# Mixing steps put in another order, and the tail's two rounds of gathers issued in a row

### What is the reference?

```python
x = x + xattn(layernorm(x), ctx)      # 16 heads, 257 keys
# RWKV mixing on xl = layernorm(x), in 64 sequences of 32
h = rmsnorm(xl, ln1_w); sh = shift(h)
k, v, r = mix_k(h, sh) @ W_key, mix_v(h, sh) @ W_value, sigmoid(mix_r(h, sh) @ W_recept)
y = xl + (r * wkv_scan(k, v, -exp(time_decay), time_first)) @ W_out
h = rmsnorm(y, ln2_w); sh = shift(h)
k2 = square(relu(mix_k2(h, sh) @ W_key2))            # 256 -> 1024
x = x + y + sigmoid(mix_r2(h, sh) @ W_recept2) * (k2 @ W_value2)
# experts on f = layernorm(x): 8 of them, two chosen for each row
gate = softmax(f @ w_gate.T); top_k(gate, 2)
x = x + sum over the two of gate_e * (gelu(f @ W1[e] + b1[e]) @ W2[e] + b2[e])
```

### Which lines change?

In the channel mixing, PE takes the receptance rows one tile at a time between the key products instead of all four after the third; ACT takes their tanh after the key loop, and for the last chunk inside it. W_out moves from after the third tile of value rows to after the second. ACT rounds the second half of the product for W_out ahead of the next chunk's high halves. DVE computes the gates of a chunk earlier in a step. In step 3 the first scatters go ahead of the remainders, and two of chunk 1's scatters into step 3 and two ahead of step 4's loop. In step 4 the third norm and the router product go ahead of the key loop, and DVE makes expert 7's float16 weights, which POOL made. In the tail POOL issues both rounds of gathers before it adds the first; the weighting of round 0 moves from POOL to ACT.

```diff
@@ -399,6 +399,8 @@
                 if tm:
                     euv_of(s, 1)
                 if s < NC:
+                    if s == NC - 1:
+                        scatter(0, 0)
                     if cm:
                         k2_lo_of(range(3))
                     if tm:
@@ -407,30 +409,38 @@
                         k2_lo_of(range(3, FC))
                     if nx:
                         first_rs(s + 1)
-                    if s >= 3:
-                        scatter(s - 3, 0)
                     if tm:
                         rw_lo_of(1)
-                    if s >= 3:
-                        scatter(s - 3, 1)
+                    if s == NC - 1:
+                        scatter(0, 1)
                     if tm:
                         pool.wait_ge(y_var, s + 1)
                         g.tensor_tensor(rs2, ve2, neghalf[:, 0:CT], ALU.pow).then_inc(y_rs, 1)
                     if nx:
                         euv_of(s + 1, 0)
+                    if s == NC - 1:
+                        third_rs()
                     if tm:
                         pool.wait_ge(h2_t, s + 1)
                         difference(d2T, h2T).then_inc(d2_t, 1)
-                    if cm:
+                    if cm and s < NC - 1:
                         third_rs()
+                    if s == NC - 1:
+                        scatter_tile(1, 0, 0)
+                        scatter_tile(1, 0, 1)
                 elif s == NC:
-                    pool.wait_ge(h2_n, NC)
-                    split_w1(NE - 1)
+                    scatter_tile(1, 0, 2)
+                    scatter_tile(1, 0, 3)
                     for f in range(FC):
                         k2_lo_of([f])
-                        scatter_tile(1, f // CT, f % CT)
+                        if f < CT:
+                            scatter_tile(1, 1, f)
+                    pool.wait_ge(w1_ready, 1)
+                    load_w1(NE - 2)
+                    pool.wait_ge(w2_ready, 1)
+                    load_w2(NE - 2)
+                    scatter(2, 0)
                     third_rs()
-                    scatter(2, 0)
                     scatter(2, 1)
                 else:
                     for a in range(NC - 1):
@@ -438,10 +448,9 @@
                         pool.sem_inc(chunks_in, 1)
                     scatter(NC - 1, 0)
                     scatter(NC - 1, 1)
-                    pool.wait_ge(back_ready, 1)
-                    split_w2(NE - 1)
                     pool.wait_ge(routed_sent[NC - 1], 2 * CT * 16)
                     pool.sem_inc(chunks_in, 1)
+                    pool.wait_ge(back_ready, 1)
 
             euv_of(0, 0)
             chunk_steps(step)
@@ -532,6 +541,21 @@
                     chunk = gate[:, r * CT:(r + 1) * CT]
                     a.activation(chunk, chunk, ACT.Exp).then_inc(sm_exp, 1)
 
+                def routed_columns():
+                    third_norm()
+                    act.wait_ge(x3_ps, r + 1)
+                    for k in range(KC):
+                        ins = a.activation(x3T[:, k], PS[:, 2 + k], ACT.Copy)
+                    ins.then_inc(x3_out, 1)
+
+                def channel_gates():
+                    for p in range(2):
+                        act.wait_ge(r2_ps, c * 2 + p + 1)
+                        a.activation(r2N[:, 2 * p:2 * p + 2], PS[:, 2 + p].rearrange("p (a n) -> p a n", a=2), ACT.Tanh,
+                                     scale=0.5 / WS).then_inc(r2_out, 1)
+
+                if s == NC:
+                    routed_columns()
                 if cm:
                     for m in range(2):
                         for k in range(KC):
@@ -540,30 +564,27 @@
                 if tm and cm:
                     value_out(s, 1)
                     gate_out(s, 1)
-                if rt:
-                    third_norm()
-                    act.wait_ge(x3_ps, r + 1)
-                    for k in range(KC):
-                        ins = a.activation(x3T[:, k], PS[:, 2 + k], ACT.Copy)
-                    ins.then_inc(x3_out, 1)
+                if rt and s != NC:
+                    routed_columns()
                 if cm:
+                    if s == NC:
+                        scores_out()
                     relu(0)
                     for f in range(1, FC + 1):
                         square(f - 1)
+                        if f == 3 and s == NC:
+                            channel_gates()
                         if f < FC:
                             relu(f)
                         square_hi(f - 1)
-                        if f == 3:
-                            for p in range(2):
-                                act.wait_ge(r2_ps, c * 2 + p + 1)
-                                a.activation(r2N[:, 2 * p:2 * p + 2], PS[:, 2 + p].rearrange("p (a n) -> p a n", a=2), ACT.Tanh,
-                                             scale=0.5 / WS).then_inc(r2_out, 1)
+                        if f == 1 and s == NC:
+                            exponent()
                         if f == 4 and tm:
                             rw_high(0)
-                        if f == 5 and rt:
+                    if s < NC:
+                        channel_gates()
+                        if rt:
                             scores_out()
-                        if f == 7 and s == NC:
-                            exponent()
                 else:
                     if tm:
                         rw_high(0)
@@ -572,13 +593,16 @@
                         exponent()
                 if nx:
                     front_rows(s + 1)
+                if tm and s:
+                    rw_high(1)
+                if rt and s < NC:
+                    exponent()
+                if nx:
                     front_high(s + 1)
                 if tm and s:
                     first_norm(s)
-                if tm:
+                if s == 0:
                     rw_high(1)
-                if rt and s < NC:
-                    exponent()
                 if tm:
                     act.wait_ge(y_rs, s + 1)
                     for i in range(CT):
@@ -750,10 +774,18 @@
                 rows = tiles_of(s, 0, CT)
                 own.mark(v.tensor_tensor(rows, rows, yN, ALU.add))
 
+            def split_last(f32, loaded, at_col, form, ready, **sizes):
+                dve.wait_ge(loaded, 16)
+                w = experts[:, NE - 1, at_col:at_col + W2_AT].rearrange(form, a=2, **sizes)
+                own.link(v.tensor_scalar(w[:, :, HI], f32, WS, None, ALU.mult))
+                v.scalar_tensor_tensor(w[:, :, LO], f32, WS, w[:, :, HI], ALU.mult, ALU.subtract).then_inc(ready, 1)
+
             def step(s, tm, cm, rt, nx):
                 c, r = s - 1, s - 2
                 if s == 1:
                     wkv_below(s, 0)
+                if s == NC:
+                    places(s - 3)
                 if cm:
                     dve.wait_ge(d2_t, s)
                     need(dve, mix2_lo, c * 4)
@@ -761,7 +793,7 @@
                         for k in range(KC):
                             v.scalar_tensor_tensor(fold((mix2f, top)[m][:, k]), fold(d2T[:, k]), vec[:, col, k:k + 1], h2T[:, k, :, 0:SQ],
                                                    ALU.mult, ALU.add).then_inc(mixed2, 1)
-                if s in (NC - 1, NC):
+                if s == NC - 1:
                     places(s - 3)
                 if tm:
                     if s != 1:
@@ -772,22 +804,23 @@
                 if tm:
                     wkv_below(s, 1)
                     wkv_ratio(s, 1)
+                if rt:
+                    gates_shift(r)
+                    gates(r)
+                if s == NC:
+                    dve.wait_ge(h2_n, NC)
+                    dve.wait_ge(mix2_lo, 4 * NC)
+                    split_last(w1f, w1_in, 0, "p (k a f) -> p k a f", w1_ready, k=KC)
+                    places(r)
+                    split_last(w2f, w2_in, W2_AT, "p (f a d) -> p f a d", w2_ready, f=FC)
+                if s > NC:
+                    places(r)
                 if nx:
                     front_low(s + 1)
-                if rt:
-                    gates_shift(r)
-                if s >= NC:
-                    gates(r)
-                if s > NC:
-                    places(r)
                 if tm:
                     time_end(s)
                 if cm:
                     channel_end(s, c)
-                if s == NC:
-                    places(r)
-                if rt and s < NC:
-                    gates(r)
 
             front_low(0)
             chunk_steps(step)
@@ -882,6 +915,12 @@
                     pe.wait_ge(kvr_out, 6 * min(s + 1, NC))
                     pe.wait_ge(y_in, min(s, NC))
                     transposed((2, 3), xn3[:, r % 2], x3_ps)
+                    if s == NC:
+                        choose(r)
+
+                def channel_rows(tiles):
+                    rows_out(2, lambda i: [(lambda part, k=k: mix216[:, 1, k, part, P * i:P * (i + 1)], w(k, WR2, D)) for k in range(KC)], r2_ps, tiles)
+
```

(37 more changed lines are left out.)

### What does the profiler show before the change?

The page is one execution under the profiler, slowest core; times in us unless marked ns, Lnnn a source line. Parts: engine busy times, 40 slices in busy tenths (PEclk is TensorE's granted clock), DMA queues, the critical chain, the costliest instruction groups (busy, mean ns, idle before and its releaser), DMA issues.

```text
span 1125.7 us, 27381 instructions
## 1 busy us (share of the span) xinstructions
PE 947.0 (84%) x9069; PEld 720.0 (64%) x9070; DVE 715.1 (64%) x1433; ACT 554.6 (49%) x1186; POOL 742.9 (66%) x1032
## 2 busy tenths in 40 slices
PE   4656899999999999997659797884926999999993
PEld 3334677777777777775334554453625888888883
DVE  5423577777777777777487585886155666753343
ACT  0332466666666666664315465462514455454550
POOL 8489766666666666665227475656848999980495
PEclk9877899999999999999679898987967999999997
DMA  8001133332232222283000000200113554531325
GB/s 302 1 19 53 38 93 91 88 89 79 79 87 81 79 79 79 80 229 90 1 1 1 1 1 1 75 5 33 66 55 115 173 167 138 167 107 56 107 79 168
DMA packets 96410, 91.58 MB, mean 81 GB/s; under 512 B 4592, under 2 KB 89712, under 8 KB 96112
## 3 DMA queue, kind: packets, MB, share of 16 engines
q1 hardware_dynamic: 51824, 46.98, 13.8%
q0 software_dynamic: 7424, 25.17, 6.9%
q10 hardware_dynamic: 37120, 18.88, 6.2%
HBM read 53.79 MB, written 37.22 MB: 81 GB/s over the span
## 4 chain that ended last, share of the span: by engine, by line
PE 65%; DVE 12%; POOL 11%; ACT 5%; issue 5%; DMA 1%; POOLq 0%; DVEq 0%; SPq 0%; ACTq 0%
PE PS L1315 10%; PE PS L1296 9%; PE PS L803 9%; PE PS L1797 6%; PE PS L1826 6%; PE PS L1814 6%; PE PS L1787 5%; PE PS L1841 4%; POOL arena L315 2%; PE PS L901 2%; PE PS L1845 1%; DVE arena L1711 1%; PE PS L820 1%; PE PS L1755 1%; ACT arena L1590 1%
## 5 line engine op out<-in xcount | busy, mean ns | idle before, releaser
L1590 ACT ACTIVATE arena<-PS 128x640 f16<-128x640 f32 x128 | 90.0, 704 | 184.3 <-PE PS L1845 184.3
L803 PE MATMUL PS<-arena 128*128 128x512 f16 (+1 forms) x768 | 151.4, 360 | 16.9 <-POOL arena L315 8.8
L1250 DVE TENSOR_TENSOR arena<-arena 128x1024 f16<-128x1024 f32 x46 | 107.3, 2352 | 89.2 <-ACT arena L1137 89.0
L1692 DVE SCALAR_TENSOR_TENSOR arena<-PS,arena 128x640 f16<-128x640 f32 x128 | 105.4, 824 | 73.3 <-ACT arena L1590 73.3
L803 PEld LDWEIGHTS PS<-arena 128*128 128x128 f16 x768 | 78.7, 103 | 84.1 <-POOL arena L315 9.8
L1315 PE MATMUL PS<-arena 128*128 128x256 f16 x1104 | 126.9, 276 | 1.6 <-DVE arena L1204 1.6
L315 POOL TENSOR_TENSOR arena<-arena 128x512 f16<-128x512 f32 (+1 forms) x64 | 85.4, 1353 | 60.5 <-ACT arena L515 28.9
L1721 DVE TENSOR_REDUCE arena<-PS 128x2 f32<-128x514 f32 x128 | 88.6, 692 | 57.5 <-PE PS L1814 57.5
L1296 PE MATMUL PS<-arena 128*128 x1104 | 124.3, 273 | 0.1
L1315 PEld LDWEIGHTS PS<-arena 128*128 x1104 | 108.9, 99 | 15.5 <-issue 2.0
L1296 PEld LDWEIGHTS PS<-arena 128*128 128x128 f16 x1104 | 107.7, 98 | 13.1 <-issue 0.4
(11 more groups left out here) (237 smaller groups left out, 1837.5 us busy)
## 6 DMA issues: line engine op xcount, KB each, us to landing
routed<-arena ACTq DMA_DIRECT2D x16, 1152.0 KB, 6.1
arena<-in_ctx_t SPq DMA_DIRECT2D x64, 257.0 KB, 2.8
arena<-in_w POOLq DMA_DIRECT2D x16, 1024.0 KB, 6.3
returned<-arena SPq DMA_DIRECT2D x1, 5888.0 KB, 27.8
arena<-routed SPq DMA_DIRECT2D x23, 256.0 KB, 2.7
returned<-arena SPq DMA_DIRECT2D x23, 256.0 KB
arena<-in_b SPq DMA_DIRECT2D x23, 128.0 KB, 2.9
arena<-in_w_all SPq DMA_DIRECT2D x1, 2312.0 KB, 12.1
```

The costliest lines, as they stand in the source:

```text
L803: ins = te.matmul(out, lhs(a), rhs(b), start=n == 0, stop=n == last)
L1250: v.tensor_tensor(hid16[:, par, f, LO], gel[:, f], hid16[:, par, f, HI], ALU.subtract).then_inc(g_lo, 1)
L1692: v.scalar_tensor_tensor(PT[:, LO], PS[:, 6:8].rearrange("p a n -> p (a n)")[:, 0:5 * P], P_SCALE, PT[:, HI], ALU.mult, ALU.subtract).then ...
```

### How fast was the old version?

| what | value |
|---|---|
| median of 3 runs (lowest to highest) | 1127.01 us (1126.87 to 1127.71) |
| the profiled execution: its time, its span | 1127.51 us, 1125.7 us |
| busy share of the span: PE, PEld, DVE, ACT, POOL | 84%, 64%, 64%, 49%, 66% |
| PE busy of 10 us: from 570, 620, 780 us | 1.97, 5.76, 3.06 us |
| DVE busy of 10 us: from 620, 660, 740 us | 9.90, 9.90, 9.86 us |
| DVE, gates of chunk 1 (L666 to L679), between the norm's end (L735) and step 3's mixing (L762) | 715.77 to 721.30 us |
| DVE, gates of chunk 2 (L666 to L679), ahead of step 4's mixing | 775.89 to 780.88 us |
| PE, 24 matmuls of W_out at a granted clock of 0.97 (from 764.57 us) | 2.63 us |
| PE, router product (L858) in step 4 | 1.69 us |
| MoE: first expert matmul, last one | 854.60 us, 1108.2 us |
| DVE: last tile's result (L1241) ends | 1108.9 us |
| PE granted clock over the span | 0.923 |

### What was expected?

The prediction saw no engine full in the mixing stage, PE full from 854 to 1100 us, then DVE waiting for gathers. Its terms, 9 + 5 + 7 + 5 = 26 us, gave 1101 us, range 1090 to 1115 us.

### Did it help?

New time over old: 0.9761, so faster.

| what | before | after |
|---|---|---|
| median (lowest to highest) | 1127.36 us (1126.87 to 1128.95), 4 runs | 1100.98 us (1098.58 to 1101.99), 4 runs |
| ratio to before | | 0.9761, interval 0.9741 to 0.978 |
| profiled execution, span | 1127.51, 1125.7 us | 1098.58, 1096.8 us |
| PE granted clock over the span | 0.923 | 0.935 |

The medians are 26.4 us apart, the two profiled executions 28.9 us. The profiled one of after is its fastest, so what its trace shows sums to a little more than the medians do.

The account below looks back on a forecast made before the run.

Parts of the forecast that it names:

- The key chain and W_out's late start in steps 1 and 2: Mixing stage, early steps: removing ACT's waits and W_out's late start saves 4.5 us for each of two steps, 9 us.
- up to 7: Mixing stage, early steps: the us a step that the diff could free, of which 4.5 were counted because DVE is busy.
- The fourth step: Mixing stage: W_out one tile earlier (2.6 us) and 5.5 us of gates gone before the next mixing, counted as 5 us.
- The last channel step: W1's 8.05 us split leaving POOL, four scatters, the router product (1.69 us) and an earlier third norm save 7 us.
- From 854 to 1100 PE is full, so an earlier start should pass through whole: Expert part: PE is full and its order untouched, so time gained before it is kept whole.
- The tail: After the experts: second gathers wait for POOL, not stores; DVE ends near 1116 instead of 1122.35, counted as 5 us.
- 1 us of queueing at the output: End of the tail: some queueing of the output, taking the tail's gain from 6 us to 5 us.
- The rival: Second gathers wait for last tiles' stores, tail loses 7 us, DVE's splits keep mixing at old length: 1134 us; slower 0.04.

### Why the prediction came out right in the time and wrong in some of its terms

The change took the kernel from 1127.36 to 1100.98 us, ratio 0.9761 (0.9741 to 0.978). In this part steps 1, 2 and 3 of the mixing stage lie between the second-norm variances of one chunk and the next; they held most of the gain, 19.7 of 28.1 us in the two traces.

The main cause is that PE gets W_out's operand sooner in these steps, and two parts of the change bring that. One is the place of W_out: a rounding on ACT and the product itself on PE. The second half of the operand was ready on DVE at 631.50 us but was rounded at 639.24, behind two norms and the next chunk's high halves. The kernel before, given nothing but this rounding ahead of the high halves and the later norm, and W_out ahead of the third value tile, took 1115.03 us (ratio 0.9893): 12.1 of the 26.4 us, 13.9 of the 19.7 in its trace. Whether the rounding or PE's order carries this was not tried apart. The other part is the shorter key chain. With everything but W_out's part in place the kernel took 1107.03 us, and steps 1 to 3 were 10.9 us shorter than before. Taken out of the changed kernel, W_out's part and the key chain are worth 5.1 us each; the key chain was not tried alone, so its price by itself stays open.

That the two share some 5 us (13.9 and 10.9 against 19.7) can be read in step 1. Counted from the second-norm variance ahead, W_out starts after 51.3 us in the kernel before, 46.8 with W_out's part alone, 47.9 with all but that part, and 45.6 with all. With W_out's part alone the rounding still stands behind the norm of the next chunk's rows, which waits for POOL and starts 42.9 us after the variance. In the changed kernel this norm starts after 40.0 us, and the rounding waits for DVE's product instead, which neither part makes earlier.

The other parts, each measured by putting it back into the changed kernel, are worth 4.1 us (tail), 4.3 us (expert weights on DVE) and 1.1 us (gates, not clear of noise).

The forecast was 1101 us, faster, and so it was. That it fits so closely is in part luck, as its terms show one by one:

- The key chain and W_out's late start in steps 1 and 2 were put at 9 us, 4.5 a step out of "up to 7", because DVE is busy over nine tenths of much of them. The traces give 7.4 + 5.8 = 13.2 us. The waits were named rightly and the size was too low, for two reasons that the traces show. DVE was full in some stretches of 10 us only; over steps 1 to 3 of the kernel before it was busy 128.3 of 180.1 us. And the forecast priced the lower clock at W_out's own 24 matmuls alone (4.46 us, 2.79 after), while over steps 1 to 3 PE's busy time fell from 155.7 us (924 matmuls) to 143.6 (909) as the granted clock went from 0.91 to 0.97. The forecast also did not say which part carries it. It told of the tanh and of the fourth key product first.
- The fourth step (step 3) was put at 5 us, 2.6 for W_out a tile earlier and the rest for 5.5 us of gates that leave the place ahead of its mixing. It got 6.5 us shorter. W_out's part alone made it 4.3 us shorter, so that was under-sized. The gates were over-sized: with them back it grew by only 1.1 us. The step that failed is that it counted the gates of chunk 0, which leave, and not those of chunk 1, which come into the same step. Step 2, into which gates only come, got 1.8 us shorter with them back, and behind step 3, where they only leave, 3.3 us more passed until the first gelu, as the mixing started 13.2 instead of 9.4 us after the variance.
- The last channel step was put at 7 us, for the 8.05 us of weight split that leave POOL, the scatters, the router product and the third norm, and brought 5.2. The step that failed is that nearly the whole split was taken to be on the path. With expert 7's weights back on POOL the kernel took 1104.58 us; the value matmuls start 5.0 us later and the first gelu 3.4 us later, so the rest of the split runs beside work that PE and ACT have anyway. And part of the 5.2 is of the gates, which the forecast had not counted here: with them back this stretch is only 1.9 us shorter than before. What the scatters, the router product and the third norm bring was not tried.
- "From 854 to 1100 PE is full, so an earlier start should pass through whole" missed by 1.8 us: from the first gelu to the last tile's result passed 252.6 instead of 250.8 us. The trace of after has two idle stretches of PE there that the one of before lacks, ahead of the two halves of the second layer's products: 1.11 us until 844.14, for a gelu remainder of DVE, and 0.47 us until 847.41. The two remainders ahead of them ran beside POOL's weight split:

```profile
837.63 6.37 DVE L1294 TENSOR_TENSOR arena<-arena 128x1024 f16<-128x1024 f32 x2 [1.29 <-ACT arena L1176]
```

  In the kernel before the same two took 1.90 and 2.55 us, and in the changed kernel with W_out's part put back 1.30 and 2.17; neither has an idle stretch of PE there, and the latter passed this part in 249.8 us. So the 1.8 us go with how these remainders fall beside POOL's work. No run moved them alone.
- The tail was put at 5 us, from the argument that the second gathers waited for POOL and not for the last stores. It brought 5.0 us, 14.1 to 9.1, and with the old order back the tail took 14.2 us. The mechanism held, the size for another reason than named. Two waits of DVE, 5.30 and 1.61 us, are gone; against them the forecast set 1 us of queueing at the output, but from DVE's last sum to the end pass 3.3 us before and 3.4 after. What was lost instead is 1.9 us in DVE's sums, whose first ran beside POOL's last one.

So terms of 9, 5, 7 and 5 us stand against 13.2, 6.5, 5.2 and 5.0, less 1.8 in the experts. That is 28.1 us in the traces, 26.4 in the medians and 26 in the forecast: misses of up to 4.2 us nearly cancel. The rival, in which the second gathers wait for the stores and the splits on DVE keep the mixing stage at its old length (1134 us), fell on both counts: the gathers are issued in one row to 1073, well ahead of the last tile's result at 1084.29, and the mixing stage from the first second-norm variance to the first gelu went from 267.6 to 242.7 us.

### What carries over to other kernels?

Look at each wait of PE and ask when the operand's producer had its own input. Where a short instruction runs much later than its input was ready, as here by 7.7 us, its place in its engine's program order is what to look at; what stands ahead of it and may stay there sets how much a move can give back. The share of busy time over a stretch says less: DVE was busy 9.90 of 10 us from 620 us on, and the step could still be made 7.4 us shorter. When work moves ahead in a pipeline of steps, count what comes into a step as well as what leaves it. Parts that shorten the same chain are to be measured both ways, alone on the old kernel and taken out of the new one, as the two answers can differ by more than two (12.1 and 5.1 us here).

### What did the runs show of the hardware?

A DVE subtraction of 128x1024 from two arena operands has no fixed time. In the trace after (the view of its one line, durations min/median/max in ns), first in 850 to 960 us, where POOL is busy with weights for 95% of the time, then from 985 us on, where it has none to make:

```profile
L1294 DVE TENSOR_TENSOR arena<-arena x21: 1226/2907/3766, 849.0 to 957.7; 128x1024 f16<-128x1024 f32 x21
```

```profile
L1294 DVE TENSOR_TENSOR arena<-arena x18: 1224/1226/1227, 987.1 to 1076.2; 128x1024 f16<-128x1024 f32 x18
```

The Trainium skill's page "SBUF — State Buffer" (section "Who interferes with whom") says that a DVE instruction with two inputs in SBUF contends with a GpSimd instruction that reads SBUF, that the shared pair of ports is an exclusive lock, and that the order of issue decides who blocks. This trace agrees in kind: 1.23 us alone, 2.9 us in the middle beside POOL.

DVE's sums in the tail after show it once more (the same view, of L1305):

```profile
L1305 DVE SCALAR_TENSOR_TENSOR arena<-arena x16: 474/476/2546, 1084.9 to 1092.9; 128x256 f32<-128x256 f32 x16
```

The one of 2.55 us is the first, from 1084.89 to 1087.44 us, while POOL's last sum runs until 1087.16; the 15 behind it took 0.47 to 0.48 us each.

PE's clock differed behind two waits of nearly the same length. After the 2.26 us wait of before, the slice from 641 to 646 us has a granted clock of 0.66, so part of it at the lower level of 1.2 GHz:

```profile
641.00:646.00 5.00, 4.86 (x30) 3.66 (x31) 1.05 (x2) 0.00 (x0) 0.08 (x1) 0.66 0.00 0
```

```profile
634.00:638.00 4.00, 3.43 (x32) 3.09 (x33) 2.58 (x4) 2.21 (x5) 0.51 (x1) 1.00 0.01 4
```

(Both are of the view by stretches; the granted clock is the third number from the end.) The first line is of the kernel before. In the second, of the kernel after, the wait of 2.34 us was followed by 24 matmuls at full clock. What differs in PE's work ahead of it is that the eight transposes of 631.14 stand right before that wait, where before there were also 24 value matmuls. So the idle time directly ahead was not by itself what set the clock, and no run here tells what did.
